# A Macaron block with a selective scan: the second stage in shorter steps, spread fills, and a separate load of the first column of B

**Profile.** The page is one execution under the profiler, slowest core; times in us unless marked ns, Lnnn a source line. Parts: engine busy times, 40 slices in busy tenths (PEclk is TensorE's granted clock), DMA queues, the critical chain, the costliest instruction groups (busy, mean ns, idle before and its releaser), DMA issues. The chain is left out here.

```text
span 4776.7 us, 37547 instructions
## 1 busy us (share of the span) xinstructions
PE 3991.7 (84%) x9232; PEld 1700.7 (36%) x9232; DVE 4298.0 (90%) x3568; ACT 2855.6 (60%) x5589; POOL 3521.1 (74%) x3194
## 2 busy tenths in 40 slices
PE   4678797978989798897978989797897978879676
PEld 1233343433334243343434334343343433334232
DVE  3499999899999999989999998989999999999995
ACT  1466666656665666666656666666666666666552
POOL 2286968778686786968778686886868778696784
PEclk8889898989999899998989999898998989999898
DMA  2302012120121212012121211212012120211200
GB/s 57 111 24 98 25 42 91 38 100 27 59 72 42 95 31 100 27 40 91 40 98 31 79 48 47 91 36 98 29 36 96 40 93 31 92 39 40 78 18 13
DMA packets 123337, 279.79 MB, mean 59 GB/s; under 512 B 20576, under 2 KB 20576, under 8 KB 123120
## 3 DMA queue, kind: packets, MB, share of 16 engines
q1 hardware_dynamic: 123120, 277.41, 17.6%
HBM read 242.72 MB, written 34.64 MB: 58 GB/s over the span
## 5 line engine op out<-in xcount | busy, mean ns | idle before, releaser
L491 POOL TENSOR_TENSOR bx<-u,b_all 128x1024 f32<-128x1024 f32 x1024 | 2412.4, 2360 | 709.6 <-DVE hs L1059 684.1
L1059 DVE TENSOR_TENSOR_SCAN hs<-hs,bx 128x1024 f32<-128x1024 f32 x1024 | 2343.1, 2288 | 229.8 <-ACT hs L619 149.8
L784 PE MATMUL ys<-prod,ident 128*128 128x512 f32 x4096 | 2011.7, 632 | 535.7 <-DVE zs L1019 452.7
L784 PEld LDWEIGHTS ys<-prod,ident 128*128 128x128 f32 x4096 | 798.1, 201 | 1608.4 <-issue 951.7
L619 ACT ACTIVATE hs<-dt,neg_a 128x512 f32<-128x512 f32 x2048 | 1331.6, 682 | 33.1 <-ACT states L615 0.2
L1036 DVE TENSOR_TENSOR prod<-hs,c_all 128x1024 f32<-128x1024 f32 x1024 | 1246.5, 1217 | 15.2
L615 ACT ACTIVATE states<-hs 128x2 f32<-128x2 f32 x1022 | 173.8, 170 | 1116.7 <-DVE prod L1036 1113.1
L748 PE MATMUL post_bank<-w_out,zs 128*128 128x512 f32 x1024 | 461.9, 594 | 13.7 <-DVE post_x L921 11.3
L748 PE MATMUL xb<-xnT,w_in 128*128 128x512 f32 x1024 | 464.2, 596 | 5.4 <-ACT zs L682 4.1
L748 PE MATMUL pre_bank<-xnT,w_in 128*128 128x512 f32 x1024 | 460.9, 593 | 2.1 <-ACT zs L682 2.1
L748 PE MATMUL post_bank<-ffn_wT,post_qT 128*128 128x512 f32 x512 | 273.7, 685 | 106.5 <-ACT post_qT L575 106.5
(11 more groups left out here) (120 smaller groups left out, 3524.8 us busy)
## 6 DMA issues: line engine op xcount, KB each, us to landing
w_in<-in_L_attn_W_in SPq DMA_DIRECT2D x256, 256.0 KB, 2.6
b_all<-params_d SPq DMA_DIRECT2D x128, 512.0 KB, 5.3
c_all<-params_d SPq DMA_DIRECT2D x128, 512.0 KB, 5.2
pre_x<-in_L_attn_x SPq DMA_DIRECT2D x64, 256.0 KB, 2.8
skip_d<-pre_l SPq DMA_DIRECT2D x64, 256.0 KB, 2.0
post_x<-skip_d SPq DMA_DIRECT2D x64, 256.0 KB, 2.7
out_dram<-post_x SPq DMA_DIRECT2D x64, 256.0 KB, 2.2
dt_raw<-params_d SPq DMA_DIRECT2D x16, 256.0 KB, 3.4
```

The costliest lines, as they stand in the source:

```text
L491: pool.tensor_tensor(bx[:, (m + 1) % 2, :, :], u[:, k % 2, :].rearrange("p (o t) -> p o t", o=1).to_broadcast((P, 2, BT)), b_all[:, 2 * q: ...
L784: ins = pe.matmul(ys[:, :], ident[:, :], prod[:, pair % PRODS, h, :], start=i + h == 0, stop=i + h == PAIRS)
L1059: dve.tensor_tensor_scan(hs[:, m % RING, :, :].rearrange("p h t -> p (h t)"), hs[:, m % RING, :, :].rearrange("p h t -> p (h t)"), bx[:, m ...
```

**Starting point.**

- time, median of 3 runs: 4778.19 us (4777.85 to 4785.04)
- time of the profiled execution: 4778.5 us
- its span: 4776.7 us
- DVE busy: 4298.0 us (90%)
- PE busy: 3991.7 us (84%)
- POOL busy: 3521.1 us (74%)
- ACT busy: 2855.6 us (60%)
- mean granted TensorE clock: 0.924 of full speed

**Task.**

```python
x = x + 0.5 * ffn(layernorm(x))          # ffn: blocks of 32 rounded to an FP6 grid, then xd @ wd.T + bias
x = x + mamba(layernorm(x))
x = x + 0.5 * ffn(layernorm(x))

def mamba(x):
    xn = rmsnorm(x) * norm_w
    x_proj, z = split(xn @ W_in)         # 1024 channels each
    xc = silu(causal_conv4(x_proj) + conv_b)
    dt_raw, B, C = split(xc @ W_x)       # 1 + 16 + 16
    dt = softplus(dt_raw * w_dt + b_dt)
    h[t] = exp(dt[t] * A) * h[t-1] + dt[t] * B[t] * xc[t]      # 1024 channels x 16 states
    y[t] = sum(h[t] * C[t]) + xc[t] * D
    return (y * silu(z)) @ W_out + x
```

**Modification.** The constants that place the work are changed. Stage one begins 4 slots earlier, its 16 fills lie in slots 24 to 51 instead of 28 to 50, stage two goes in steps of 6 slots and ends at slot 33 instead of 44, and the SiLU batches and part of the projections move. The first column of B no longer comes from the loaded B: a small DMA stores it from the parameters and another loads it broadcast, and at a block's start POOL adds the carried state to each pair's column as that pair is loaded. On ACT, the first column's decay and its reset are split: the decay in pair 5 of a channel group, the reset in pair 7 (before: both in pair 6). On PE, the sums of the slot behind the gate come after the other parts of that slot.

```diff
-AHEAD = -11
+AHEAD = -15
...
-IN_SLOT = [28, 31, 34, 37, 40, 43, 46, 49, 29, 32, 35, 38, 41, 44, 47, 50]
+IN_SLOT = [24, 28, 31, 35, 38, 42, 45, 49, 26, 30, 33, 37, 40, 44, 47, 51]
 IN_TURN = [sorted(IN_SLOT).index(m) for m in IN_SLOT]
-SILU_SLOT = [38, 38, 38, 47, 47, 47, 53, 53]
-Z_SILU_SLOT = [8, 8, 15, 15, 15, 21, 21, 21]
-PROJ_SLOT = [45, 46, 46, 48, 49, 50, 54, 54]
-W_SLOT = (0, 27)
+SILU_SLOT = [37, 37, 37, 47, 47, 47, 53, 53]
+Z_SILU_SLOT = [6, 6, 6, 12, 12, 12, 20, 20]
+PROJ_SLOT = [38, 39, 41, 48, 49, 50, 54, 54]
+W_SLOT = (0, 23)
...
 Y_LOAD, Y_OUT, Y_RES, Y_RSTD, Y_QUANT, Y_TRANS, Y_EVAC, Y_FFN, Y_LAST, Y_STORE = (
-    5, 3, 7, 8, 12, 16, 17, 17, 19, 20)
-POST_STEP = 8
+    4, 3, 5, 6, 7, 12, 13, 13, 14, 15)
+POST_STEP = 6
...
+                    wait(sp, first_b_loaded, nb * 16)
+                    with nc.allow_non_contiguous_dma(reason="one column of sixteen rows"):
+                        sp.dma_start(first_b_d, params[1:1 + NS, 0:1]).then_inc(first_b_stored, 16)
                     sp.dma_start(params_d, params).then_inc(params_stored, 16)
...
+                    wait(sp, first_b_stored, (nb + 1) * 16)
+                    wait(sp, first_b_scaled, nb * CH)
+                    sp.dma_start(first_b[:, :], first_b_d.rearrange("n o -> o n").to_broadcast((P, NS)))\
+                        .then_inc(first_b_loaded, 16)
...
                 u0 = u[:, k % 2, 0:1]
-                if k == 0:
-                    for q in range(PAIRS):
-                        pool.wait_ge(b_loaded[q], (b + 1) * 16)
-                    wait(pool, state_in_b, g)
-                    pool.tensor_scalar(first_b[:, :], b_all[:, :, 0], 1.0, None, ALU.mult).then_inc(first_b_kept, 1)
...
-                wait(pool, bx_ready, g * PAIRS)
-                pool.tensor_tensor(b_all[:, :, 0], scaled_b[:, :], kept_state[:, :], ALU.add).then_inc(state_in_b, 1)
+                if k:
+                    wait(pool, bx_ready, g * PAIRS)
+                    pool.tensor_tensor(b_all[:, :, 0], scaled_b[:, :], kept_state[:, :], ALU.add)\
+                        .then_inc(state_in_b, 1)
+
+            def carry_into_pair(b, q):
+
+                pool.wait_ge(b_loaded[q], (b + 1) * 16)
+                pool.tensor_tensor(b_all[:, 2 * q:2 * q + 2, 0], scaled_b[:, 2 * q:2 * q + 2],
+                                   kept_state[:, 2 * q:2 * q + 2], ALU.add).then_inc(state_in_b, 1)
...
+                if k == 0:
+                    carry_into_pair(g // CH, q)
...
+            def reset_column(g):
+
+                k = g % CH
                 act.wait_ge(first_decay_ready, g + 1)
                 act.wait_ge(u_ready, g + 1)
                 act.activation(dt[:, k % 2, 0:1], reset[:, :], ACT.Copy).then_inc(reset_set, 1)
...
                 if pre_on and m == SLOTS - 1:
-                    first_column((b + 1) * CH)
+                    reset_column((b + 1) * CH)
+                if scan and k < CH - 1 and q == PAIRS - 1:
+                    reset_column(b * CH + k + 1)
...
-                    if q == 6:
+                    if q == 5:
                         first_column(b * CH + k + 1)
+                if pre_on and m == SLOTS - 2:
+                    first_column((b + 1) * CH)
...
-                for pair in (k * PAIRS + i for i in SUMS[q]):
-                    if (scan if pair >= 0 else post_on):
-                        add_pair(b, pair)
+                def sums():
+                    for pair in (k * PAIRS + i for i in SUMS[q]):
+                        if (scan if pair >= 0 else post_on):
+                            add_pair(b, pair)
+
+                if q != GATE + 1:
+                    sums()
                 for part in pre_parts(b, par, m, pre_on, ahead_on):
                     pre_part(*part)
                 if post_on:
                     post_part(b - 1, (par - 1) % B_SZ, m)
+                if q == GATE + 1:
+                    sums()
```

More of the change, by code:

```diff
@@ L153, in build @@
         params_d = nc.dram_tensor("params_d", [NP, BT], f32, kind="Internal").ap()
+        first_b_d = nc.dram_tensor("first_b_d", [NS, 1], f32, kind="Internal").ap()
         skip_d = nc.dram_tensor("skip_d", [SKIPS, TILES, P, DM], f32, kind="Internal").ap()
@@ L243, in build @@
         state_decayed = sem("state_decayed")
-        first_b_kept = sem("first_b_kept")
+        first_b_stored = sem("first_b_stored")
+        first_b_loaded = sem("first_b_loaded")
         state_in_b = sem("state_in_b")
@@ L462, in carry_in @@
                 u0 = u[:, k % 2, 0:1]
-                if k == 0:
-                    for q in range(PAIRS):
-                        pool.wait_ge(b_loaded[q], (b + 1) * 16)
-                    wait(pool, state_in_b, g)
-                    pool.tensor_scalar(first_b[:, :], b_all[:, :, 0], 1.0, None, ALU.mult).then_inc(first_b_kept, 1)
                 pool.wait_ge(first_decay_ready, g + 1)
                 wait(pool, state_kept, (b - B_SZ) * SLOTS + (k + 1) * PAIRS)
-                wait(pool, state_in_b, g)
+                wait(pool, state_in_b, g + b * (PAIRS - 1) + (PAIRS - 1 if k else 0))
                 pool.tensor_tensor(kept_state[:, :], first_decay[:, :], states[:, b % B_SZ, k * NS:(k + 1) * NS],
@@ L473, in carry_in @@
                 pool.wait_ge(u_ready, g + 1)
-                pool.wait_ge(first_b_kept, b + 1)
+                pool.wait_ge(first_b_loaded, (b + 1) * 16)
                 pool.tensor_scalar(scaled_b[:, :], first_b[:, :], u0, None, ALU.mult).then_inc(first_b_scaled, 1)
@@ L485, in next_pair @@
                 n2 = b * SLOTS + m + 1
+                g = b * CH + (m + 1) // PAIRS
                 if q == 0:
-                    carry_in(b * CH + (m + 1) // PAIRS)
-                    pool.wait_ge(first_u_set, b * CH + (m + 1) // PAIRS + 1)
-                    pool.wait_ge(state_in_b, b * CH + (m + 1) // PAIRS + 1)
+                    carry_in(g)
+                    pool.wait_ge(first_u_set, g + 1)
+                if k == 0:
+                    carry_into_pair(g // CH, q)
+                if k == 0 or q == 0:
+                    pool.wait_ge(state_in_b, g + 1 + g // CH * (PAIRS - 1) + (PAIRS - 1 if k else q))
                 wait(pool, scanned, n2 - 1)
@@ L642, in pre_part @@
                     wait(act, params_stored, nb * 16)
+                    wait(act, first_b_stored, nb * 16)
                     evacuate(pre, nb * TILES + j)
```

**Predicted.** The prediction took VectorE to bound the kernel and subtracted block's start, gate and ScalarE's decays: 4778 - 36 - 22 - 20 = 4700 us, between 4620 and 4785 us 8 times in 10.

**Effect.** Change in run time: +5.7%.

The changed kernel takes 5051.4 us (median of 4 runs, 5043.1 to 5055.54) against 4778.02 us before: a ratio of 1.0569, with a 95% interval of 1.055 to 1.0588. It is 273 us slower.

What follows compares the result with a forecast made beforehand.

Steps and rivals of the forecast that it cites:

- The step that failed: Whole kernel: VectorE's work stays, so only its waits shorten; 259 us of waits are the most that can come back.
- The way to the slower side: Stage two packed into slots 3 to 33: residual may wait for its FFN, adding 128 us, 4828 us; slower: 0.16.
- Block's start: First scan of a block needs only the first pair's load of B, not all eight: 36 us over 15 starts.
- Gate: Gate's waits for TensorE's sums, behind a fill and second-stage transposes that move apart: 22 of 30.5 us come back.
- ScalarE's decays: Scans' waits for ScalarE's decays: most stay with six SiLU batches a block; fewer collisions return 20 of 149.8 us.

**Why the prediction was wrong.**

The main cause of the slowdown is that VectorE reads stage two's results one slot after TensorE was given the work. For each tile of stage two, TensorE does the output projection, VectorE adds the residual to it, TensorE does the second FFN, and VectorE adds it in the last step. The change put the residual one slot behind the second half of the output projection (three before) and the last step one slot behind the second FFN (two before). TensorE takes its queue in order and can be several slots' worth of work behind, and VectorE, which sets the time, stands and waits: 422 us for the two reads in the changed kernel, 43 before. With both reads (and the steps of stage two that hang on them) one slot later and nothing else but one load, the changed kernel took 4761.51 us instead of 5051.4. With stage two in steps of 7 slots, the same one slot was worth 172 us (4919.41 to 4747.12). Where stage two stands against the first-stage FFN on TensorE is a smaller matter: with stage two moved two slots later and the distances kept, 326 of the 422 us stayed and the kernel took 4948.81 us. The distance alone does not decide either: with only stage two's constants changed in the kernel before (4965.32 us), the residuals of two of the four tiles waited 0.5 us in all over 15 blocks, those of the other two 107 us, at the same one slot. Why TensorE is late just there is not shown for every tile.

- That VectorE bounds the kernel and that its work stays the same: right. It was busy 4298.0 us before and 4315.6 after.
- The step that failed: "The change takes no work from VectorE, so it can only shorten waits." The prediction summed up old waits and put new ones at nothing in its likeliest case. New ones came to 447 us (379 for stage two, 68 for the product, which writes what TensorE sums) against 200 us that came back.
- The way to the slower side was named with the right mechanism, at 4828 us and with a chance of 0.16; the kernel came out 223 us beyond it. It counted only the last step behind the FFN, four waits a block, 128 us; that wait grew by 125 us. It left out the same distance at the residual, which grew by 254 us and is the largest single term, and the product's 68 us.
- It left the state of TensorE's queue out of the sum. What counted was how late that queue runs around a given slot: in one block of the changed kernel, with 6.10 us of first-stage FFN and 7.03 us of output projection in a row, a quiet slot of 3.46 us between order and read is too little.
- Block's start, 36 us forecast because the first u B no longer waits for all loads of B: the mechanism was right, the size too large. The first scan's waits at the 15 later blocks, 37.9 us before, are gone, but the second scan now waits 17.3 us there, so 20.6 us came back. With stage two alone changed and the old block start, 34.9 us stayed. That all of the scans' waits for u B fell by 34.5 us (79.1 to 44.6) is near the forecast by luck: part of it went in other slots.
- Gate, 22 us forecast: the gate's waits for TensorE's sums fell by 26.2 us (30.5 to 4.3), but the gain was not one to keep. With stage two alone changed they were 2.8 us, and in the two kernels with the reads one slot later (4747.12 and 4761.51 us) 52.0 and 58.0 us, more than before. The new order of the sums in one slot of eight had no part in the fall (with the old order in the changed kernel: 4.1 us) and delayed the product: with the old order alone the changed kernel took 5004.17 us, 47 less. The prediction did not price this reorder at all.
- ScalarE's decays, 20 us forecast of 149.8: mis-sized, 139.7 came back. The waits up to slot 34 of a block, 76.7 us, fell to 8.1 with stage two alone changed; its own work on ScalarE was moved there and VectorE waited elsewhere, and these two are not told apart. The waits in slots 40 and 49, 73.1 us, stayed with stage two alone (77.1) and fell to under 8 only with the other parts of the change.

Even with the distances mended the forecast of 4700 us was not reached. In the kernel of 4747.12 us the scans waited 44 us instead of 229 and stage two 44 us as before, but product and gate waited 174 us for TensorE's sums (30.5 before). Those waits take 143 of the 185 us that the scans gave back. Nearly all of the product's 122 us lie in slots 4, 12 and 36 of a block, each one slot behind delayed sums. What the old order of the sums would do in that kernel was not tried.

**What to carry to other kernels.**

When a pipeline's step is shortened, look at each consumer on the bounding engine and ask how far behind its producer's queue runs at that place: a result that is read by the bounding engine needs slack, and where one side of a shared buffer has to wait, let it be the engine with idle time. Here one slot more in front of VectorE's reads was worth 290 us, and TensorE's waits for VectorE that came with it were 48 us. A sum of waits that a change may remove is only half a forecast: the other half is every distance that it shortens, priced the same way. And a wait that goes can come up elsewhere: with the reads one slot later and steps of 7 slots, the scans gave back 185 us and the kernel gained 28.

**What the runs showed of the hardware.**

In the stretch below TensorE did its next work behind a pause at the lower clock, and a result hung on that work. Over the whole kernel the first-stage FFN's matmuls took 820 ns in the mean, 619 before, and TensorE stood idle 163.7 us just ahead of them, 9.6 before. The windows around one such FFN in the changed kernel (span; busy time and instructions of PE, PEld, DVE, ACT and POOL; granted clock, share of the DMA, GB/s):

```profile
2630.00:2637.00 7.00, 5.08 (x15) 2.04 (x13) 6.96 (x7) 6.88 (x12) 4.67 (x16) 1.00 0.10 39
2637.00:2641.00 4.00, 0.00 (x0) 0.00 (x0) 3.41 (x3) 3.96 (x7) 4.00 (x2) 1.00 0.43 131
2641.00:2647.00 6.00, 3.55 (x8) 1.22 (x8) 6.00 (x9) 3.50 (x8) 5.53 (x8) 0.59 0.00 0
2647.00:2652.50 5.50, 5.01 (x6) 2.19 (x7) 5.46 (x5) 3.82 (x9) 5.42 (x4) 0.51 0.00 0
2653.40:2660.30 6.90, 6.90 (x18) 3.05 (x17) 1.04 (x2) 0.35 (x1) 4.81 (x4) 1.00 0.00 0
```

TensorE did nothing from 2637 to 2641, then worked 3.55 of 6 us at a granted clock of 0.59, and did most of the FFN at 0.51, which is the 1.2 GHz level; the output projection behind it ran at 1.00, the 2.4 GHz level. Eight matmuls of this shape took 6.10 us here (the FFN from 2647.49), nearly all of it at the lower level, and 3.60 us at the upper (output projection, from 2615.32). The Trainium skill, page "TensorE: Matmul & The Clock Gate", section "What's actually happening", names half and full rate as the gate's two levels; the two stretches at 0.51 and 1.00 agree. The lower clock is not the cause of the loss: the kernel with steps of 7 slots and distances of two, which took 4747.12 us, has the same FFN at 828 ns.
